# A decoder block on one core: norm application, one convolution tap and |z| move to ScalarE, and the two rotary products of a query tile become one instruction

### What does this kernel compute?

```python
x = x + ssm(layernorm(x))        # 32 sequences x 64 tokens, width 256
x = x + xattn(layernorm(x), ctx) # 16 heads, query width 192 a head
x = x + ffn(layernorm(x))        # 8 experts, top 2, and a shared one

# ssm: convolution of 4 taps, silu, projections, softplus, recurrence over time
xc = silu(conv1d(x, conv_w, groups=256) + conv_b)
proj = xc @ x_proj_w.T                    # dt_raw, B, C
dt = softplus(dt_raw @ dt_proj_w.T + dt_proj_b)
# for each of 16 states: h[t] = exp(dt*A) * h[t-1] + dt * B * xc;  y += C * h
# xattn: the query's rotary step
q_big = q_big * cos + rotate_half(q_big) * sin
```

### What does the change do?

ScalarE applies the first norm, as an activation with a scale and a bias for each token; VectorE makes the bias (minus mean times the inverse deviation) in one small instruction. ScalarE also makes the first tap of the convolution, with the bias, from its own eviction. It evicts z a second time with the function Abs, so that VectorE's instruction for minus |z| falls away and the exponential takes a scale of -1. The two products of a query tile become one instruction over cosine and sine, with the bank broadcast over both.

```diff
@@ -29,7 +29,7 @@
 UNITS = [0, 0, 0, 0, 1, 2, 2, 2, 1, 0, 1, 1, 1, 1, 0, 1, 1, 0, 1, 1, 0, 0]
 TAIL_AT = (3, 6)
 
-FRONT = [[], ["split", "abs"], ["log1p"], ["series"], ["dt"], [], [], []]
+FRONT = [[], ["split"], ["log1p"], ["series"], ["dt"], [], [], []]
 LOG_AT = 2
 X3_EARLY = 1
 assert len(UNITS) == HP + 1 + MT and sum(UNITS) == NS
@@ -52,18 +52,18 @@
 
 def ln_out(k):
 
-    return 3 * TT // LN_PARTS[k] + 6
-
-
-CONV_N = KD * TAPS
+    return 3 * TT // LN_PARTS[k] + 6 if k else 2 * TT + 7
+
+
+CONV_N = KD * (TAPS - 1)
 SPLITS = HP + MT
-SP_M, SP_DT, SP_N = 1, 12, 13
+SP_DT, SP_N = 11, 12
 SMALL = 1 / 64
 SPLIT_N = 4
 UNIT_N = 4
 TAIL_YT, TAIL_X1, TAIL_N = 2, 4, 4
 KV_N = 5
-PROD_N = 2 * QT
+PROD_N = QT
 SM_MAX, SM_N = 1, 2
 FOLD_Q = (3, 3, 3, 3, 2, 2)
 FOLD_P = {9: 1, 10: 1, 11: 1, 12: 1, 13: 1, 14: 1, 15: 2}
@@ -276,9 +276,9 @@
         names = """ld_ident ld_const ld_mix ld_prep1 ld_prep2 ld_x_0 ld_x_1 ld_c ld_w13_0 ld_w13_1 ld_w2_0 ld_w2_1 ld_w2_2 out_done
             gate_split hq_lo x3_lo minus_ready
             fold_hi pe_fold fold_lo w13_hi pe_w13 w13_lo st_w_0 st_w_1 st_w_2 st_w13_0 st_w13_1 ld_w_0 ld_w_1 ld_w_2
-            mem_set a_ready conv_scaled ln1 ln2 ln3 pow1 pow2 pow3
+            mem_set a_ready conv_scaled ln1 ln2 ln3 act_xn act_tap pow1 pow2 pow3
             pe_x1t act_conv_in conv act_tanh xc_ready pe_proj act_dt_raw act_bc_hi act_bc_part bc_split
-            pe_z act_z softplus act_e act_ln pe_b pe_c act_da unit hc y_tail y_add
+            pe_z act_z act_zs softplus act_e act_ln pe_b pe_c act_da unit hc y_tail y_add
             tail pe_yt pe_x2t act_hq
             kv pe_kv act_kb pe_qb prod_done pe_qp act_qp pe_sc softmax act_ex pool_at pe_at act_at pe_ctx
             act_ctx pe_wo x2_ready pe_x3t act_x3t pe_logit act_ge gate pe_comb act_comb pe_hu pe_g act_tf
@@ -533,6 +533,25 @@
             act.wait_ge(*s.at("ld_mix", 7 * 16))
             nc.scalar.activation(a_neg[:, :, :], a_neg[:, :, :], ACT.Exp).then_inc(s["a_ready"], 1)
 
+            def front_xn(g):
+
+                act.wait_ge(*s.at("ln1", (g + 1) * ln_out(0)))
+                for t in range(TT):
+                    nc.scalar.activation(xn1[:, t, :], x_raws[g % 2][:, t, :], ACT.Identity,
+                                         bias=ln_s[0][:, 2, t:t + 1],
+                                         scale=ln_s[0][:, 1, t:t + 1]).then_inc(s["act_xn"], 1)
+
+            def front_tap(g):
+
+                if g == 0:
+                    act.wait_ge(*s.at("conv_scaled", 2))
+                    act.wait_ge(*s.at("mem_set", 8))
+                act.wait_ge(*s.at("act_conv_in", (g + 1) * KD))
+                for k in range(KD):
+                    nc.scalar.activation(acc[:, k, :].rearrange("p (b t) -> p b t", b=NB), conv_in[:, k, :, 0:SEQ],
+                                         ACT.Identity, bias=conv_b[:, k:k + 1],
+                                         scale=conv_w[:, k, 0:1]).then_inc(s["act_tap"], 1)
+
             def front_conv_in(g):
                 act.wait_ge(*s.at("pe_x1t", g + 1))
                 for k in range(KD):
@@ -554,11 +573,14 @@
                 act.wait_ge(*s.at("pe_z", g + 1))
                 for k in range(KD):
                     nc.scalar.activation(zs[:, k, :], z_ps[k][:, :], ACT.Identity,
+                                         bias=dt_b[:, k:k + 1]).then_inc(s["act_zs"], 1)
+                for k in range(KD):
+                    nc.scalar.activation(sp_e[:, k, :], z_ps[k][:, :], ACT.Abs,
                                          bias=dt_b[:, k:k + 1]).then_inc(s["act_z"], 1)
 
             def front_log(g):
-                act.wait_ge(*s.at("softplus", g * SP_N + SP_M))
-                nc.scalar.activation(sp_e[:, :, :], sp_e[:, :, :], ACT.Exp).then_inc(s["act_e"], 1)
+                act.wait_ge(*s.at("act_z", (g + 1) * KD))
+                nc.scalar.activation(sp_e[:, :, :], sp_e[:, :, :], ACT.Exp, scale=-1.0).then_inc(s["act_e"], 1)
                 act.wait_ge(*s.at("act_e", g + 1))
                 nc.scalar.activation(sp_ln[:, :, :], sp_e[:, :, :], ACT.Ln, bias=1.0).then_inc(s["act_ln"], 1)
 
@@ -629,7 +651,9 @@
             act.wait_ge(*s.at("a_ready", 1))
             nc.scalar.mul(a_neg[:, :, :], a_neg[:, :, :], -1.0).then_inc(s["a_ready"], 1)
             act.wait_ge(*s.at("a_ready", 2))
+            front_xn(0)
             front_conv_in(0)
+            front_tap(0)
             front_tanh(0)
             front_proj(0)
             front_z(0)
@@ -691,7 +715,9 @@
 
             def body(g, ahead):
                 if ahead:
+                    front_xn(g + 1)
                     front_conv_in(g + 1)
+                    front_tap(g + 1)
                 for p in range(HP):
                     now = states(p, ahead)
                     early, late = ([m for m in SPLIT_AT[p][i:i + 1] if g == 0 and m is not None] for i in range(2))
@@ -783,6 +809,10 @@
                 step.link(V.tensor_tensor(w[:, 2, ts], w[:, 2, ts], w[:, 0, ts], ALU.mult))
                 step.link(V.tensor_scalar(w[:, 2, ts], w[:, 2, ts], -0.5, 1.5, ALU.mult, ALU.add))
                 step.link(V.tensor_tensor(w[:, 1, ts], w[:, 2, ts], w[:, 1, ts], ALU.mult))
+                if k == 0:
+                    step.mark(V.scalar_tensor_tensor(out=w[:, 2, ts], in0=mv[:, ts, 0], scalar=-1.0,
+                                                     in1=w[:, 1, ts], op0=ALU.mult, op1=ALU.mult))
+                    return
                 for t in tiles:
                     step.mark(V.tensor_scalar(xn[:, t, :], x[:, t, :], mv[:, t, 0:1], w[:, 1, t:t + 1],
                                               ALU.subtract, ALU.mult))
@@ -795,18 +825,15 @@
 
             def front_conv(g):
                 conv.start(g)
-                dve.wait_ge(*s.at("act_conv_in", (g + 1) * KD))
-                for j in range(TAPS):
+                dve.wait_ge(*s.at("act_tap", (g + 1) * KD))
+                for j in range(1, TAPS):
                     for k in range(KD):
                         o = acc[:, k, :].rearrange("p (b t) -> p b t", b=NB)
-                        i_ = conv_in[:, k, :, j:j + SEQ]
-                        if j:
-                            dve.wait_ge(*conv.at(KD * (j - 1) + k + 1))
-                            conv.mark(V.scalar_tensor_tensor(out=o, in0=i_, scalar=conv_w[:, k, j:j + 1], in1=o,
-                                                             op0=ALU.mult, op1=ALU.add))
-                        else:
-                            conv.mark(V.tensor_scalar(o, i_, conv_w[:, k, 0:1], conv_b[:, k:k + 1],
-                                                      ALU.mult, ALU.add))
+                        if j > 1:
+                            dve.wait_ge(*conv.at(KD * (j - 2) + k + 1))
+                        conv.mark(V.scalar_tensor_tensor(out=o, in0=conv_in[:, k, :, j:j + SEQ],
+                                                         scalar=conv_w[:, k, j:j + 1], in1=o,
+                                                         op0=ALU.mult, op1=ALU.add))
 
             def front_silu(g):
                 dve.wait_ge(*s.at("act_tanh", g + 1))
@@ -826,15 +853,11 @@
                 split.link(V.tensor_copy(bc_hi[64:96], bc_r[64:96, :]))
                 split.mark(V.tensor_tensor(bc_parts[64:96, :], bc_r[64:96, :], bc_hi[64:96], ALU.subtract))
 
-            def front_abs(g):
+            def front_log1p(g):
+
+
                 soft.start(g)
-                dve.wait_ge(*s.at("act_z", (g + 1) * KD))
-                soft.mark(V.scalar_tensor_tensor(out=sp_e[:, :, :], in0=zs, scalar=-1.0, in1=zs,
-                                                 op0=ALU.mult, op1=ALU.min))
-
-            def front_log1p(g):
-
-
+                dve.wait_ge(*s.at("act_zs", (g + 1) * KD))
                 dve.wait_ge(*s.at("act_e", g + 1))
                 soft.link(V.tensor_scalar(sp_c, sp_e[:, :, :], 1.0, -1.0, ALU.add, ALU.add))
                 soft.link(V.tensor_tensor(sp_c, sp_e[:, :, :], sp_c, ALU.subtract))
@@ -937,11 +960,11 @@
                 dve.wait_ge(*s.at("pe_qp", n))
                 for t in range(QT):
                     dve.wait_ge(*s.at("pe_qb", n * QT + t + 1))
-                    for c in range(2):
-                        tab = rope_q[:, c, t, :].unsqueeze(1).to_broadcast([P, NB, SEQ])
-                        V.tensor_tensor(prod[:, t, c, :].rearrange("p (b s) -> p b s", b=NB),
-                                        q_ps[t][:, :].rearrange("p (b s) -> p b s", b=NB), tab,
-                                        ALU.mult).then_inc(s["prod_done"], 1)
+                    src = q_ps[t][:, :].rearrange("p (b s) -> p b s", b=NB).unsqueeze(1)
+                    tab = rope_q[:, :, t, :].unsqueeze(2)
+                    V.tensor_tensor(prod[:, t, :, :].rearrange("p c (b s) -> p c b s", b=NB),
+                                    src.to_broadcast([P, 2, NB, SEQ]), tab.to_broadcast([P, 2, NB, SEQ]),
+                                    ALU.mult).then_inc(s["prod_done"], 1)
 
```

(7 more changed lines are left out.)

### Where does the old version spend its time?

How to read it: one execution, slowest core, us unless ns; L and a number is a source line. 1 busy time by engine, 2 the same in 40 slices (tenths; PEclk the granted TensorE clock), 3 DMA queues, 4 the chain that set the end, 5 groups by cost and what they waited for, 6 DMA issues and landing times.

```text
span 1155.7 us, 12431 instructions
## 1 busy us (share of the span) xinstructions
PE 909.8 (79%) x4387; PEld 639.7 (55%) x4387; DVE 842.8 (73%) x1199; ACT 368.6 (32%) x1039; POOL 302.2 (26%) x184
## 2 busy tenths in 40 slices
PE   2263769889777778998867778997866698999898
PEld 1151555555455556565555556665654465667776
DVE  4899986477687888589979888589979885341531
ACT  1453424445312321453403221445303221343121
POOL 4024310011333651011333740010335640110031
PEclk9775569889787889999868889999958799999899
DMA  7039001432212214211002314121002223210151
GB/s 236 28 137 327 1 19 55 137 132 83 81 43 74 91 55 149 84 56 55 1 1 82 105 37 155 56 73 37 1 4 92 91 76 110 80 55 28 37 173 51
DMA packets 43997, 92.02 MB, mean 80 GB/s; under 512 B 8032, under 2 KB 19552, under 8 KB 43328
## 3 DMA queue, kind: packets, MB, share of 16 engines
q1 hardware_dynamic: 43936, 91.23, 23.8%
HBM read 76.02 MB, written 15.20 MB: 79 GB/s over the span
## 4 chain that ended last, share of the span: by engine, by line
DVE 43%; PE 41%; issue 7%; ACT 6%; POOL 1%; DMA 1%; SPq 0%; DVEq 0%; ACTq 0%; POOLq 0%
PE bank L1100 17%; DVE h L891 11%; PE bank L1206 9%; DVE v L878 5%; PE bank L1238 3%; DVE da L883 3%; DVE v L885 3%; PE bank L1325 3%; DVE region L942 3%; DVE h L870 3%; PE bank L1219 2%; DVE region L969 2%; PE bank L1249 1%; DVE region L970 1%; PE bank L1358 1%
## 5 line engine op out<-in xcount | busy, mean ns | idle before, releaser
L1100 PE MATMUL bank<-x_hi,w_hl 128*128 128x512 f32 x752 | 279.7, 434 | 42.2 <-DVE region L969 41.1
L1100 PEld LDWEIGHTS bank<-x_hi,w_hl 128*128 128x128 f32 x752 | 152.3, 203 | 90.6 <-issue 56.9
L478 POOL TENSOR_TENSOR y<-y,h 128x1024 f32<-128x1024 f32 x52 | 136.3, 2620 | 112.8 <-DVE h L891 112.8
L891 DVE TENSOR_TENSOR_SCAN h<-da,v 128x1024 f32<-128x1024 f32 x64 | 158.5, 2477 | 2.2
L1100 PE MATMUL bank<-x_lo,w_hl 128*128 128x512 f32 x376 | 155.6, 414 | 0.0
L530 ACT ACTIVATE region<-bank 128x512 f32<-128x512 f32 x148 | 88.0, 598 | 206.4 <-PE bank L1206 102.2
L486 POOL TENSOR_TENSOR region<-region,sm_s 128x512 f32<-128x512 f32 x32 | 39.6, 1238 | 408.8 <-DVE sm_s L960 408.8
L1206 PE MATMUL bank<-region,n_mat 128*64 128x512 f32 x512 | 127.8, 645 | 14.7 <-DVE region L942 14.7
L492 POOL TENSOR_TENSOR region<-region 128x512 f32<-128x512 f32 x52 | 86.6, 1665 | 194.8 <-ACT region L530 158.5
L942 DVE TENSOR_TENSOR region<-bank,rope_q 128x512 f32<-128x512 f32 x192 | 121.9, 685 | 21.4 <-PE bank L1100 19.5
L1100 PE MATMUL bank<-bc_parts,sel_bc 96*128 96x512 bf16 x128 | 48.9, 465 | 63.8 <-DVE h L870 59.3
(11 more groups left out here) (159 smaller groups left out, 1335.0 us busy)
## 6 DMA issues: line engine op xcount, KB each, us to landing
w_hl<-w_split SPq DMA_DIRECT2D x52, 512.0 KB, 3.9
w_hl<-w_split SPq DMA_DIRECT2D x32, 768.0 KB, 4.4
w_split<-w_hl SPq DMA_DIRECT2D x13, 512.0 KB, 3.3
w<-in_w SPq DMA_DIRECT2D x52, 128.0 KB, 2.6
w_split<-w_hl SPq DMA_DIRECT2D x8, 768.0 KB, 3.3
w<-in_w SPq DMA_DIRECT2D x13, 256.0 KB, 3.6
x_raw<-in_x SPq DMA_DIRECT2D x4, 512.0 KB, 4.7
region<-in_wq SPq DMA_DIRECT2D x1, 2048.0 KB, 11.5
```

The lines of the kernel that those rows point to most:

```text
L478: nc.gpsimd.tensor_tensor(y[:, :, :], y[:, :, :], h[:, last % SLOTS], ALU.add).then_inc(s["y_add"], 1)
L891: steps.link(V.tensor_tensor_scan(h[:, n % SLOTS].rearrange("p k t -> p (k t)"), da[:, n % 2].rearrange("p k t -> p (k t)"), v[:, :, :].re ...
L1100: last = mm(b, l, r, start=i_ == 0, stop=i_ == len(pairs) - 1)
```

### What were the times without the change?

| | before |
|---|---|
| median of 3 runs | 1159.57 us (1158.35 to 1160.46) |
| profiled execution: time, span | 1157.58 us, 1155.7 us |
| PE busy, share of the span | 909.8 us, 79% |
| DVE busy | 842.8 us, 73% |
| ACT busy | 368.6 us, 32% |
| POOL busy | 302.2 us, 26% |
| chain that ended last | DVE 43%, PE 41%, issue 7%, ACT 6% |

### What happened to the run time?

The kernel now needs 0.83% more time.

The changed kernel took 1167.45 us (median of five runs, 1166.01 to 1171.18), the kernel before 1158.35 us beside it (also five runs): a ratio of 1.0083, 95% interval 1.006 to 1.0105, that is 0.8% slower. The profiled execution's span went from 1155.7 to 1165.1 us.

A forecast was written before the change was run, and what follows sets the result against it. VectorE was taken to bound group starts and pairs from the fifth on, TensorE the first query pairs, with ScalarE slack. Terms: -3.5 - 3.3 + 1.8 = -5.0 us, giving 1154.5 us, range 1148 to 1160.

The forecast's parts named there:

- first front: First group's work up to its state units: norm, transposes and taps on ScalarE cost time, |z| returns some; net 1.8 us later.
- Its own way to a longer time: ScalarE's longer queue delays transposes and evictions, group starts give nothing, TensorE's clock falls, late front stays: 1161 us; slower 0.10.
- the group starts: Norm application leaves VectorE's chain and wide products shorten it: 1.1 us at three starts, 0.2 at the fourth, 3.5 us.
- |z| on ScalarE: In the first front |z| no longer queues behind the split, which returns 0.5 to 1.1 of 1.24 us.
- the products: In query pairs with scan units, wide products at 1.13 us save 0.27 a pair; four pairs in three groups, 3.3 us.
- the steady part: Work after the first front: gains of 3.5 us at the group starts and 3.3 us in pairs with scan units.

### Why was the prediction wrong?

**The main cause.** The kernel became slower because three expert stages, which the change does not touch, got 8.0 us longer together (74.58, 74.59, 74.58 us before; 75.71, 74.56, 81.46 after), of 9.4 us by which the span grew. An expert stage runs from the scan of the ninth of a group's 16 state units to the addition that closes the units. In it VectorE's floor (which bounds the scan's input from below) and scan of a unit compete with GpSimd's multiply for an expert tile and its addition of a state, and whoever starts first makes the other wait. The edits of these runs moved the engines against each other in time, and so changed that order. With two waits that hold GpSimd's multiply until VectorE's floor of units 12 and 16 is done, the changed kernel took 0.9931 of the time before (0.9916 to 0.9945) instead of 1.0083, and its stages 72.66, 72.52 and 72.54 us.

| kernel | the three expert stages, us | time against before |
|---|---|---|
| before | 74.58, 74.59, 74.58 | 1 |
| changed | 75.71, 74.56, 81.46 | 1.0083 |
| changed, first norm ahead of the load | 74.57, 81.34, 81.18 | 1.0068 |
| changed, two products | 74.55, 74.57, 81.31 | 1.0066 |
| wide product alone | 75.73, 81.16, 81.39 | 1.0099 |
| before, first front delayed | 75.73, 76.69, 74.55 | 1.0053 |
| changed, order fixed | 72.66, 72.52, 72.54 | 0.9931 |
| changed, order fixed, first norm ahead of the load | 72.49, 72.56, 72.52 | 0.9934 |
| wide product alone, order fixed | 72.65, 72.63, 72.63 | 0.9917 |
| before, order fixed | 72.63, 72.63, 72.53 | 0.9942 |

**The step that failed: leaving the untouched stages out of the sum.** The prediction (1154.5 us, range 1148 to 1160) added the gains and losses of the edited places and put the expert stages at nothing, without a reason. Its own way to a longer time (a late first front, no gain at the group starts, 1161 us) had the late front right, but the group starts did gain, and most of the loss lay in the stages. In the changed kernel's third stage GpSimd's multiply began 0.45 us ahead of VectorE's floor of unit 12, before 0.41 us behind it. The floor then took 1.75 us instead of 0.69 and the scan 4.31 instead of 3.25: 2.1 us. The same came again at unit 16, 2.1 us. The other 2.6 us are TensorE's last 15 matmuls of that stage (6.21 us instead of 3.59), mostly at the lower of its two clock levels (granted 0.57) after 5.04 us of idling; before, they ran at the upper one (1.00) after 2.45 us of idling. The first stage lost the same 2.1 us at unit 12 and won back 0.96 at unit 16, where the scan began ahead of the multiply (2.29 us instead of 3.25).

At unit 14 the multiply began first in every stage of all ten profiles, those of the kernel before too: floor 1.78 to 1.79 us, scan 4.31. The two waits do not touch that unit, and no run removed this loss.

The Trainium skill, page "SBUF — State Buffer", section "Who interferes with whom", says that GpSimd shares one of VectorE's two pairs of ports, as an exclusive lock, and that of two instructions that need it the one that issues first holds it for its whole length. The traces agree: the floor that began at 899.29 us ended 0.55 us after the multiply (898.84 + 1.65 = 900.49), and the scan of 2.29 us that began at 901.07 ended 2.14 us after the addition (900.46 + 2.78 = 903.24).

**What puts the multiply first is how fast TensorE ran just ahead of it.** The multiply waits for a gate product of TensorE. In all 18 stages without the waits the floor of unit 12 began 3.35 us after TensorE resumed from idling, and six matmuls stood between that and the gate product. They took 1.45 to 1.72 us (granted clock 0.83 to 1.00) in the ten stages where the multiply won, so that the gate product began 1.63 to 1.90 us ahead of the floor; in the eight where it lost they took 2.05 to 2.38 us (granted 0.58 to 0.69), and it began 0.96 to 1.30 us ahead. In the third stage they took 2.30 us at 0.60 before and 1.47 us at 1.00 after. At unit 16 the floor began 14.97 to 14.98 us after TensorE's last long idling in all 18 stages; the 52 matmuls between that and the gate product took 13.15 to 13.44 us in the six where the multiply won and 13.79 to 14.42 in the other twelve. So here a stage got longer where TensorE ran faster. This is read from the traces; no run changed the clock alone. Why the clock was lower there in some stages stays open: in the third stage TensorE had idled 2.15 us just before in the one kernel and 2.13 in the other. A late first front is not needed: the wide product alone, with the first front as early as before, had two stages of over 81 us.

**The first front was the right loss, mis-sized.** The work of the first group up to its state units was to end 1.8 us later; the first scan came 5.05 us later. Applying the norm took 2.08 us on ScalarE instead of 1.3, the transposes 1.95 instead of 1.1, the taps 1.53 instead of 1.2, TensorE's projection of B and C, which the forecast did not have, took 2.98 us instead of 2.11, and |z| on ScalarE returned about 0.6 us, the lower end of what was forecast. The third unit of that group then started a further 1.2 us late, waiting for a decay that ScalarE makes behind its evictions.

The norm was priced from plain evictions. An eviction of 512 elements takes 597 ns, one with a bias per partition 684, and the tap with scale and bias per partition, which reads no bank, 808. The Trainium skill, page "ScalarE: Activation LUTs", section "What ACT_TABLE_LOAD costs", gives about 93 ns for each such operand; the trace has 87 for the first and 124 for the second.

**The group starts came out as argued, the products too small.** Taking the norm's application off VectorE, with the wide products, was to give 1.1 us at each of three group starts and 0.2 at the fourth. It gave 1.23 us at two, 0.15 at the first, where no result of a group before is added and TensorE's query set the start, and nothing at the fourth. A trio of wide products back to back takes 3.49 us instead of 3.67, a saving of 0.18 us where 0.27 was forecast. Each was priced at 1.13 us, the part that such an instruction adds to the chain behind another; the first of a trio takes its whole 1.22 us.

**What the change is worth with the order fixed.** Between the profiles of the changed kernel and the kernel before, both with the two waits, the changed kernel's first scan is 3.2 us late, although its load landed 0.8 us earlier; from the tail of the first group's layer to the last group's end it gains 3.3 us, and ends 0.8 us behind. The times do not separate the two (0.9931, 0.9916 to 0.9945, against 0.9942, 0.9924 to 0.9961). So the forecast gain of 5.0 us is not there either: the steady part gave about half of the 6.8 us, and the front took back what it gave.

### What carries over to other kernels?

Where two engines make each other wait, as VectorE and GpSimd did here, and nothing fixes which comes first, an edit elsewhere can change the length of stages that it does not touch; compare the same stage in both traces, instruction by instruction, before blaming the edit. A wait that fixes the order in favour of the engine on the critical path can be worth more than the edit: two waits took 0.6% off the unchanged kernel (0.9942), while the change behind the same waits gave nothing measurable (0.9931 against 0.9942). Price work that moves to another engine by that engine's rows of the same operand forms, and ask what that engine's queue stands behind at its first use.

### What did the runs show of the hardware that was not expected?

A scan of 1024 elements took 2.29 us alone, 3.25 behind a GpSimd multiply that had begun just before it, and 4.31 behind a GpSimd addition; the floor took 0.69 us, or 1.75 to 1.79 behind the multiply. One wide product with two broadcasts takes 1.22 us where two of half the size take 685 ns each, but three back to back save only 0.18 us in 3.67, since the short ones overlap. The third stage got longer where TensorE ran at its upper clock level: six matmuls in 1.47 us instead of 2.30 let GpSimd's multiply in ahead of VectorE's floor. And with every instruction of the stages unchanged, a delay of 4.8 us at the first scan lengthened one later stage by 1.15 and another by 2.10 us.
